# Reordering the slots of a pipelined gated cross-attention block

### What does this kernel compute?

```python
# attention
q, k, v = x @ Wq.T, context @ k_rows.T, context @ v_rows.T   # x is layernorm(x) here
q, k = rmsnorm(q), rmsnorm(k)                                # per head of 8
attn = softmax(q k^T / sqrt(8)); out = attn @ v
# block
x = x + tanh(g_xattn) * attention(layernorm(x), ctx_2048)
x = x + tanh(g_ffn) * ((silu(y @ w_gate.T) * (y @ w_up.T)) @ w_down.T)   # y = layernorm(x)
```

### What does the change do?

The first pair's LayerNorm and its t_hi and t_lo are taken out of the first slot and stand ahead of VectorE's zeroing of kz and vz and around the q,k,v weight splits. TensorE's projection is called in two parts, q and k first in the slot and v after the y transposes, and ScalarE takes its squares first. y_ps moves from the transposes' bank to the second score bank. The first down projection of a group waits for h_lo chunk by chunk. The last group's output is stored in four transfers instead of one.

```diff
--- before.py
+++ after.py
@@ -109,6 +109,13 @@
         work(pair, *more)
 
 
+FIRST = Step(0, 0, 0, False)
+
+
+def is_first(s):
+    return not s.looped and (s.grp, s.q) == (0, 0)
+
+
 def wait(eng, sem, value):
 
     if not isinstance(value, int) or value > 0:
@@ -181,7 +188,7 @@
         tr_ps, qk_ps, o_ps = bank[3:6]
         s_ps = bank[6:8]
         v_ps = tr_ps[:, 0:DIM]
-        y_ps = tr_ps[:, DIM:2 * DIM]
+        y_ps = s_ps[1][:, 0:DIM]
 
         def kz_rows(low, a):
 
@@ -311,25 +318,26 @@
                                                cbuf[:, s.q, k * P:(k + 1) * P], ident32[:, :])
                 last.then_inc(S["tr_done"], 1)
 
-            def project(s):
+            def project(s, part):
 
                 if not s.looped:
                     pe.wait_ge(S["w_lo"], QKV_PIECES)
                 pe.wait_ge(S["tT_hi_done"], s.done())
                 pe.wait_ge(S["tT_lo_done"], s.done())
 
-                def one(o, part, col):
+                def one(o, source, col):
                     for k in range(KD):
-                        last = product(o, (tT_hi[:, KD * part + k, :], tT_lo[:, KD * part + k, :]),
+                        last = product(o, (tT_hi[:, KD * source + k, :], tT_lo[:, KD * source + k, :]),
                                        (wqkv_hi[:, k, col:col + DIM], wqkv_lo[:, k, col:col + DIM]),
                                        k == 0, k == KD - 1)
                     return last
 
-                wait(pe, S["norm_done"], s.done(1))
-                one(qk_ps[:, 0:DIM], 0, 0)
-                one(qk_ps[:, DIM:2 * DIM], 1, DIM).then_inc(S["qk_done"], 1)
-                wait(pe, S["yT_lo_done"], s.done(3))
-                one(v_ps, 1, 2 * DIM).then_inc(S["v_done"], 1)
+                if part == "qk":
+                    wait(pe, S["norm_done"], s.done(1))
+                    one(qk_ps[:, 0:DIM], 0, 0)
+                    one(qk_ps[:, DIM:2 * DIM], 1, DIM).then_inc(S["qk_done"], 1)
+                else:
+                    one(v_ps, 1, 2 * DIM).then_inc(S["v_done"], 1)
 
             def scores(s, r):
 
@@ -337,6 +345,7 @@
                     pe.wait_ge(S["qT_done"], s.done(0, 16))
                     pe.wait_ge(S["kT_done"], s.done(0, 32))
                     wait(pe, S["p_done"], s.done(1, 2 * ROUNDS))
+                    wait(pe, S["yT_lo_done"], s.done(2))
                 else:
                     pe.wait_ge(S["p_done"], s.part(2, 2 * ROUNDS))
                 for tt in range(TPR):
@@ -376,7 +385,7 @@
             def y_transposes(s):
 
                 pe.wait_ge(S["yn_done"], s.done())
-                pe.wait_ge(S["tT_lo_done"], s.done(-3) if s.back(-3).exists() else PAIRS)
+                pe.wait_ge(S["p_done"], s.done(-1, 2 * ROUNDS) if s.back(-1).exists() else 2 * ROUNDS * PAIRS)
                 for k in range(KD):
                     last = nc.tensor.transpose(y_ps[:, k * P:(k + 1) * P], yn[:, s.ring(2), k * P:(k + 1) * P],
                                                ident32[:, :])
@@ -389,8 +398,7 @@
                 if piece[0] == "D":
                     _, j, part = piece
                     if (j, part) == (0, 0):
-                        pe.wait_ge(S["h_hi_done"], s.group_count(CH, 1))
-                        pe.wait_ge(S["h_lo_done"], s.group_count(CH, 1))
+                        pe.wait_ge(S["gt_done"], s.group_count(CH, 1))
                         if not s.looped:
                             pe.wait_ge(S["w_lo"], len(pieces))
                     if j >= 3 and part == 0:
@@ -398,6 +406,8 @@
                     o = ffn_bank(piece)[:, 0:DIM]
                     tok = slice(j * P, (j + 1) * P)
                     for c in range(CH // 2 * part, CH // 2 * (part + 1)):
+                        if j == 0:
+                            pe.wait_ge(S["h_lo_done"], s.group_count(CH, 2, c + 1))
                         last = product(o, (h_hi[:, c, tok], h_lo[:, c, tok]), (wdn_hi[:, c, :], wdn_lo[:, c, :]),
                                        c == 0, c == CH - 1)
                     if part:
@@ -424,12 +434,12 @@
                 last.then_inc(S["up_done"], 1)
 
             pe.wait_ge(S["ident_made"], 2)
-            pe.wait_ge(S["zeroed"], 2)
 
             def emit(s):
+                run(project, s.back(1), "qk")
                 run(attend, s.back(3), 1)
                 run(y_transposes, s.back(4))
-                run(project, s.back(1))
+                run(project, s.back(1), "v")
                 ffn_piece(s.back(2), 0)
                 run(out_transposes, s.back(3))
                 run(transposes, s)
@@ -518,23 +528,31 @@
 
                 if s.looped or s.grp >= 2:
                     if s.q == 1:
-                        act.wait_ge(S["out_ready"], s.group_count(GROUP, 1))
-                        act.dma_start(out_g[s.turn - 1, s.half, :, :, :], obuf[:, :, :]).then_inc(S["out_stored"], 16)
+                        last = not s.looped and s.grp - 2 == GROUPS - 1
+                        for j in range(GROUP) if last else (None,):
+                            rows = slice(0, GROUP) if j is None else slice(j, j + 1)
+                            act.wait_ge(S["out_ready"], s.group_count(GROUP, 2, rows.stop))
+                            act.dma_start(out_g[s.turn - 1, s.half, :, rows, :],
+                                          obuf[:, rows, :]).then_inc(S["out_stored"], 16)
                     elif s.q == 2:
                         act.wait_ge(S["out_stored"], s.group_count(16, 1))
 
             for i in range(QKV_PIECES):
                 split_weights(i)
-            act.wait_ge(S["gate_in"], 32)
-            nc.scalar.activation(tgates[:, :], gates[:, :], ACT.Tanh).then_inc(S["tanh_g"], 1)
+
+            def squash_gates():
+
+                act.wait_ge(S["gate_in"], 32)
+                nc.scalar.activation(tgates[:, :], gates[:, :], ACT.Tanh).then_inc(S["tanh_g"], 1)
 
             def emit(s):
+                run(squares, s.back(1))
                 run(take_oT, s.back(3))
                 run(y_hi, s.back(4))
-                run(squares, s.back(1))
                 run(take_v, s.back(1))
                 ffn_event(s.back(2), 0)
-                run(t_hi, s)
+                if not is_first(s):
+                    run(t_hi, s)
                 run(exps, s.back(2), 0)
                 ffn_event(s.back(2), 1)
                 ffn_event(s.back(2), 2)
@@ -546,23 +564,19 @@
                 split_more(s)
                 ffn_event(s.back(2), 5)
 
+            run(t_hi, FIRST)
+            squash_gates()
+            act.wait_ge(S["zeroed"], 2)
             act.wait_ge(S["kz_zeroed"], 1)
             slots(act, emit)
-            act.wait_ge(S["out_stored"], 16 * GROUPS)
+            act.wait_ge(S["out_stored"], 16 * (GROUPS - 1 + GROUP))
 
 
         @block.vector
         def _(dve):
             v = nc.vector
-            v.memset(kz_flat[:, :], 0.0).then_inc(S["kz_zeroed"], 1)
             v.memset(one_and_half[:, :], 1.5)
             v.memset(neg_half[:, :], -0.5).then_inc(S["const_made"], 1)
-
-            v.memset(vz_flat[:, :], 0.0).then_inc(S["zeroed"], 1)
-            dve.wait_ge(S["zeroed"], 1)
-            for a in range(2):
-                last = v.memset(vz[SEQ * a:SEQ * (a + 1), :, :, :, a, HD], 1.0)
-            last.then_inc(S["zeroed"], 1)
 
             def split_weights(i):
                 dve.wait_ge(S["w_hi"], i + 1)
@@ -689,25 +703,34 @@
                     dve.wait_ge(S["gt_done"], s.group_count(CH, 1, c + 1))
                     v.tensor_tensor(buf, buf, ffn_bank(piece)[:, :], ALU.mult).then_inc(S["h_done"], 1)
 
-            for i in range(QKV_PIECES):
-                split_weights(i)
-            dve.wait_ge(S["tanh_g"], 1)
-            v.tensor_scalar(ffn_gate[:, :], tgates[:, 1:2], 0.5, None, ALU.mult).then_inc(S["gate_half"], 1)
-            dve.wait_ge(S["gate_half"], 1)
+            def zero_and_halve_gate():
+
+                v.memset(vz_flat[:, :], 0.0).then_inc(S["zeroed"], 1)
+                dve.wait_ge(S["zeroed"], 1)
+                for a in range(2):
+                    last = v.memset(vz[SEQ * a:SEQ * (a + 1), :, :, :, a, HD], 1.0)
+                last.then_inc(S["zeroed"], 1)
+                v.memset(kz_flat[:, :], 0.0).then_inc(S["kz_zeroed"], 1)
+                dve.wait_ge(S["tanh_g"], 1)
+                v.tensor_scalar(ffn_gate[:, :], tgates[:, 1:2], 0.5, None, ALU.mult).then_inc(S["gate_half"], 1)
+                dve.wait_ge(S["gate_half"], 1)
 
             def emit(s):
-                run(first_stats, s)
-                run(first_mean, s)
+                if not is_first(s):
+                    run(first_stats, s)
+                    run(first_mean, s)
                 run(y_lo, s.back(4))
                 run(sums_of_squares, s.back(1))
                 run(half_means, s.back(1))
                 run(guess, s.back(1))
-                run(first_norm, s)
+                if not is_first(s):
+                    run(first_norm, s)
```

(10 more changed lines are left out.)

### What does the profiler show before the change?

One profiled execution on the slowest core, in us unless ns is written; L12 is line 12 of the kernel. 1 busy time (PEld: TensorE's weight loads), 2 busy tenths in 40 slices (PEclk: granted clock), 3 DMA queues, 4 the chain that ended last, 5 costly groups with the idle time before them and its releaser, 6 DMA issues.

```text
span 535.6 us, 14465 instructions
## 1 busy us (share of the span) xinstructions
PE 474.7 (89%) x5504; PEld 401.5 (75%) x5504; DVE 340.2 (64%) x783; ACT 269.6 (50%) x586; POOL 306.5 (57%) x649
## 2 busy tenths in 40 slices
PE   0566665999999999999999999999999999889977
PEld 0555555777987789778977798878977897669866
DVE  4468555777677775777577767777577756733431
ACT  2355454666456653665356645665366635540330
POOL 1445555777557765677467755776567746730340
PEclk9997767999999999999999999999999999989999
DMA  6067444443443444644453344444453444300101
GB/s 215 0 159 174 84 87 88 81 72 70 82 99 62 78 82 82 108 71 80 81 119 71 68 79 103 62 81 80 83 109 67 80 80 100 59 3 1 39 0 40
DMA packets 117083, 42.58 MB, mean 79 GB/s; under 512 B 102944, under 2 KB 116256, under 8 KB 117024
## 3 DMA queue, kind: packets, MB, share of 16 engines
q1 hardware_dynamic: 112800, 37.50, 36.9%
q10 hardware_dynamic: 4224, 4.19, 2.3%
HBM read 12.32 MB, written 4.19 MB: 31 GB/s over the span
## 4 chain that ended last, share of the span: by engine, by line
PE 53%; DVE 21%; issue 8%; ACT 8%; POOL 4%; DMA 2%; SPq 2%; DVEq 0%; ACTq 0%
PE bank L297 16%; PE bank L299 14%; PE bank L298 14%; DVE hb L690 5%; DVE hb L685 3%; ACT hb L511 3%; DVE qk L614 3%; DVE yn L660 2%; PE bank L363 2%; PE bank L348 2%; DVE q L624 2%; ACT oT L500 2%; DMA kT<-kz 2%; PE bank L373 1%; ACT h_hi L515 1%
## 5 line engine op out<-in xcount | busy, mean ns | idle before, releaser
L776 POOL TENSOR_TENSOR h_lo<-hb,h_hi 128x512 fp32r<-128x512 f32 x64 | 82.2, 1285 | 59.3 <-ACT h_hi L515 59.3
L297 PE MATMUL bank<-yT_hi,wup_hi 128*128 128x512 f32 x256 | 105.4, 412 | 0.0
L298 PE MATMUL bank<-yT_lo,wup_hi 128*128 128x512 f32 x256 | 102.0, 398 | 0.0
L299 PE MATMUL bank<-yT_hi,wup_lo 128*128 128x512 f32 x256 | 101.6, 397 | 0.0
L461 ACT ACTIVATE p<-bank 128x512 f32<-128x512 f32 x128 | 69.4, 597 | 22.3 <-PE bank L348 21.4
L297 PE MATMUL bank<-wdn_hi,h_hi 128*128 128x256 f32 x256 | 74.1, 289 | 4.8 <-issue 4.8
L297 PE MATMUL bank<-wqkv_hi,tT_hi 128*128 128x256 f32 x192 | 64.2, 334 | 11.4 <-DVE yT_lo L666 6.0
L685 DVE SCALAR_TENSOR_TENSOR hb<-hb,bank 128x512 f32<-128x512 f32 x64 | 44.0, 687 | 45.9 <-ACT hb L511 45.8
L299 PE MATMUL bank<-wdn_hi,h_lo 128*128 128x256 f32 x256 | 71.9, 281 | 0.0
L298 PE MATMUL bank<-wdn_lo,h_hi 128*128 128x256 f32 x256 | 71.8, 281 | 0.0
L767 POOL TENSOR_TENSOR kz<-qk,kz 128x256 f16<-128x256 f32 x64 | 47.3, 757 | 31.9 <-ACT kz L494 31.9
(11 more groups left out here) (69 smaller groups left out, 953.0 us busy)
## 6 DMA issues: line engine op xcount, KB each, us to landing
xbuf<-x SPq DMA_DIRECT2D x32, 128.0 KB, 2.1
cbuf<-ctx_in SPq DMA_DIRECT2D x32, 128.0 KB, 2.2
out<-obuf ACTq DMA_DIRECT2D x8, 512.0 KB, 2.9
stage<-w_up SPq DMA_DIRECT2D x4, 512.0 KB, 4.7
kT<-kz SPq DMA_TRANSPOSE x64, 4.4
stage<-w_down SPq DMA_DIRECT2D x2, 512.0 KB, 4.9
stage<-w_qkv SPq DMA_DIRECT2D x2, 384.0 KB, 3.6
qT<-q SPq DMA_TRANSPOSE x32, 3.3
```

Of the source, the lines that this page charges most:

```text
L297: mm(o, lh, rh, start=first, stop=False)
L298: mm(o, lh, rl, start=False, stop=False)
L299: return mm(o, ll, rh, start=False, stop=last)
L776: g.tensor_tensor(h_lo[:, c, :], hb[:, c % 3, :], h_hi[:, c, :].bitcast(F32), ALU.subtract).then_inc(S["h_lo_done"], 1)
```

### What were the times without the change?

| | before |
|---|---|
| median of 3 runs | 538.13 us (537.24 to 540.28) |
| profiled execution | 537.76 us, span 535.6 us |
| PE busy | 474.7 us (89%) |
| DVE busy | 340.2 us (64%) |
| POOL busy | 306.5 us (57%) |
| ACT busy | 269.6 us (50%) |
| PE busy and granted clock, 60 to 100 us | 27.63 of 40 us, 0.74 |
| PE busy and granted clock, 100 to 300 us | 195.81 of 200 us, 1.00 |

### What happened to the run time?

New time over old: 0.970, so faster.

The changed kernel takes 523.26 us (median of 4 runs, 521.85 to 524.39) against 539.20 us before in the same comparison: a ratio of 0.970, 95% interval 0.964 to 0.975. The profiled executions differ by 13.1 us in span (535.6 and 522.5); that of the kernel before (537.76 us) was near the lowest of its times, that of the changed kernel (524.39 us) the highest of its own. What follows divides these 13.1 us.

The account below looks back on a forecast made before the run. TensorE was taken to bound the kernel from about 100 us on, latency chains before that and at the very end. The terms 5 + 2 + 2 + 2.4 + 0.8 = 12 us gave 526 us, range 519 to 532.

Parts of the forecast that it names:

- the head: Kernel's start: LayerNorm runs while the weights load, so the first sum of squares starts near 12.7 instead of 17.86; 5 us.
- The short slots: Four slots short of work, 50 to 90 us: q,k first takes y transposes out of the chain, 0.5 us each, 2 us.
- The steady slots: Steady slots: v projection's 0.5 us wait goes, most returns as a wait for xn; 0.1 us over 22 slots, 2 us.
- the way to a slower kernel: Steady slots: later sum of squares delays k's DMA transposes, scores wait 0.9 us over 22 slots; 548 us, chance of slower 0.02.
- The last down projection: Kernel's end: seven of eight chunks, 0.35 us each, run in the 2.85 us idle for the last h_lo; 2.4 us.
- The last store: Kernel's end: last store a quarter as large, saving 0.8 us of the 3.3 between its issue and the span's end.

### Why was the prediction right, and where its steps were not?

Forecast were 526 us with a range of 519 to 532; measured were 523.26. The direction, the head and the small gain in the middle came as forecast. The reason for the small gain, and the size of the last stage, did not.

**Main cause.** The larger part of the gain is idle time taken out at the two ends of the kernel. The first sum of squares starts 4.6 us earlier because VectorE no longer zeroes two buffers and waits for the gates before the first LayerNorm; with the head alone put back the kernel took 528.65 us. TensorE no longer stands idle 1.90 and 2.85 us before the first down projection of the last two groups; with that wait alone put back it took 529.70 us, and the stretch from the last t_lo to the last output tile (obuf) grew by 5.8 us. The rest is the new order of TensorE's projections together with y's new bank: with these two put back it took 528.50 us, and the trace was 3.3 us longer. The three medians lie 5.4, 6.4 and 5.2 us above the changed kernel's 523.26. VectorE makes one t_lo in each slot, so the 24 steady slots are measured from the 8th t_lo to the 32nd. In them the new bank for y is worth 8.0 us (347.41 us with order and bank put back, 339.39 with the order alone), and 6.6 us of it are lost by projecting q and k first. So the steady part gave 1.4 us and not 8. That loss shows in the traces: all four kernels with q,k first and whole transposes took 344.6 to 346.0 us for the 24 slots. By the whole time the order alone is not clear: with it put back the kernel took 520.17 us, 3.1 less, and the intervals of the two ratios overlap.

**The head, forecast 5 us.** Measured 4.6 us in the traces of before and after. Putting it back moved the first sum of squares by 5.35 us and the 8th t_lo by 5.0, so it is carried through the whole chain of short slots. Right.

**The short slots, forecast 2 us.** The 8th t_lo came 6.6 us earlier, 4.6 of them from the head: 2.0 us. From the first sum of squares to the 8th t_lo it took 77.1 us before, 76.6 with order and bank put back, 76.8 with the order alone, and 75.1 in the changed kernel. So q,k first gave 1.5 to 1.7 of the 2.0 us. Its size was right, but not its even spread of 0.5 us a slot: of the four slots meant, one gained 1.2 us, one 0.7 and the other two 0.1 together. That it works by taking the y transposes out of the chain was not tested by itself.

**The steady slots, forecast 2 us: the sum was near by luck, the step was wrong.** Measured were 1.4 us. The step said that 0.4 of the v projection's 0.5 us a slot would come back as a wait for xn, since y_lo, moved behind the q,k projection, delays the sum of squares. That wait exists but is small. A slot that waits for nothing else takes 14.12 us with q,k first and about 14.0 with the old order; with y_lo moved behind xn, the transposes of the output and of x take 0.97 us instead of 1.10. Over 24 slots 0.1 us each is some 2.4 us, an estimate. What took most of the gain was the DMA transpose of k. In the kernel before, the scores at 311.36 stood 0.64 us behind the landing of kT (issued at 306.25, 4.46 us to land), and that was no slack to keep: most of it was the v projection's stall. With y in its new bank the stall is gone, in either order, and kT lands 0.1 to 0.3 us ahead of the scores in most slots that do not wait (every fourth slot kept more, up to 1.7 us). Where kT comes a little later, they wait: in the changed kernel 7 steady times, 4.3 us of idle time. In three of the seven the second transpose took 5.1 to 5.5 us to land; in the other four it was issued 2.4 to 2.9 us behind the first instead of 1.4, because the first held SyncE's queue for longer. With 7/8 of the second transpose left out, all seven went, the 24 slots took 6.1 us less (4.8 of them behind these waits, 1.0 behind one more at 88.6 us, at the start of the first slot), and the kernel 514.38 us. The prediction had named this as the way to a slower kernel, at 0.9 us in every slot; it came at 0.35 to 0.94 us in 7 of 24 slots, so it took back most of the steady gain and no more.

The changed kernel's kT at two slots, by tile, the first in a slot whose scores waited 0.80 us, the second in the slot before it, whose scores did not:

```profile
L271 SPq DMA_TRANSPOSE kT<-kz x2: 1342/1666/1990, 297.0 to 298.3; - x2
...
DMA to landing us min/median/max: 4.0/4.7/5.4
```

```profile
L271 SPq DMA_TRANSPOSE kT<-kz x2: 1345/1696/2046, 282.7 to 284.1; - x2
...
DMA to landing us min/median/max: 4.1/4.3/4.5
```

The second transpose was issued 1.4 us behind the first in both and took 0.9 us longer to land in the slot that waited: 298.3 + 5.4 = 303.7, and the scores began at 303.86; 284.1 + 4.5 = 288.6, and they began at 288.87.

Why q,k first meets more of these waits than the old order (4.3 us in 7 waits against 1.8 us in 4) is not settled. It is not the later sum of squares: with y_lo moved behind it, it began 1.2 us earlier and the scores waited for kT as often. Nor does k come later to its queue: in most slots without a wait the first transpose of k is issued about 6.0 us ahead of the scores in both orders. With the old order no second transpose was issued late, and three of its slow landings fell into the slots with more slack.

**The last down projection, forecast 2.4 us: a term of the sum that was sized too small.** The prediction took the idle 2.85 us before the last group's down projection, of which seven chunks at 0.35 us would be saved, and missed its twin of 1.90 us before that of the second-last group. TensorE's waits of the kernel before held both in one line, "issue, 4.8 us, 2 times". Between the last pair's scores and the second-last down projection the lead of the changed kernel grew from 7.2 to 9.3 us (482.52 against 473.21), and to the last obuf it grew to 11.9: 2.1 us for the first wait and 2.6 for the second. With both waits put back alone the stretch grew by 5.8 us, about 1.0 of it because the granted clock was 0.50 instead of 0.70 in the 5.6 us from the last pair's scores on. On the other side TensorE sat idle 3.4 us before the last pair's scores, for kT, and 2.4 us before the change. The stretch gave 3.9 us in all.

**The last store, forecast 0.8 us.** From the last obuf to the end: 3.85 us before, 2.65 after, 1.2 us less, read from the two traces alone, since no run put the store back by itself. The Trainium skill, page "DMA: Bandwidth & Descriptors", section "Anatomy of one DMA — SWDGE (gpsimd) path", gives for transfers issued by GpSimd about 2.0 us fixed and the rest by bytes; that would be, as an estimate, 3.2 us for 512 KB and 2.3 for 128 KB. The stores here are issued by ScalarE, and both land sooner than that: the 512 KB one of before 2.94 us behind its issue, the 128 KB one after 1.71 us. The trace agrees in that more than half of the time stays when three quarters of the bytes go, but the fall is 1.2 us and not the 0.9 of the estimate.

```profile
out<-obuf ACTq DMA_DIRECT2D x1, 128.0 KB, 1.7
```

In sum: 4.6 + 2.0 + 1.4 + 3.9 + 1.2 = 13.1 us between the two profiled executions, against a forecast of 12. The medians differ by 15.9, and no trace divides the 2.8 us between them; single executions of the kernel before ranged from 537.2 to 542.2 us. The forecast of 12 was near although one wait of 2 us was not counted and the steady term came out for another reason than the one given.

### What carries over to other kernels?

When a stall in each slot is removed, look at every other arrival that comes inside the stalled time: its slack was the stall, and it ends at the new edge. Here TensorE's waits showed one releaser for 17 of the slots and almost none for kT, yet with the first gone and q,k first, bringing less of kT was worth 6 us. Read waits by their count as well as by their sum, since two equal stalls in one line are easily priced as one. And when a change has two parts that free the same thing, time each by itself: in the steady slots the bank alone gave more than bank and order together, while the short slots gained by the order.

The way out is not simply a second queue for k: the Trainium skill, page "DMA: Bandwidth & Descriptors", section "Silent corruption: two transposing streams in flight at once", says that transposes issued from two engines must not be in flight together. No run here shows it; all transposes of this kernel are issued from one.

### What did the runs show of the hardware?

A DMA transpose of one size took different times in different slots. The first of a slot landed 3.8 to 4.2 us behind its issue in most steady slots and up to 5.7 in others (5.6 for the one issued at 232.4 in the kernel before). The second, issued 1.4 us behind it, took 4.3 to 4.8 us in most, and up to 5.5 in others (5.4 for the one issued at 298.3 in the changed kernel). In four slots of the changed kernel the first held SyncE's queue for 2.4 to 2.9 us instead of 1.3; the second then landed 3.7 to 3.9 us behind its own, later issue, and the pair as a whole 6.3 to 6.7 us behind the first issue instead of about 5.9. What sets it was not found.

In the short slots TensorE's granted clock moves between its two levels, 1.2 and 2.4 GHz, and the same stretch can come out at either. With y_lo behind the sum of squares one slot near 65 us took 8.7 us instead of 12.4. The windows of 5 us show it (columns: us, PE busy, granted clock, DMA share, GB/s), first with y_lo moved, then the changed kernel:

```profile
65.00:70.00 5.00, 4.69 (x104) 1.00 0.29 56
```

```profile
65.00:70.00 5.00, 2.96 (x57) 0.70 0.15 50
```

TensorE stayed at the upper level through that stretch, and the projection and the attention of one pair passed in it almost without a wait. The next slot gave some of it back (12.9 against 12.0 us). Whether the moved y_lo brought this or the one execution did is not known: it was the fastest of its four, by 3.2 us. A gain of this kind is not to be counted on.
